# Edge preparation of a graph layer: transfers and checks in another order, and groups of rows normalized between copies

### What does this kernel compute?

```
def gnn(x, src, dst, W_l, b_l, W_r, gamma, beta):           # x: (6250, 256) float32, already layer-normalized
    msg_sum = segment_sum(x[src], dst, num_segments=6250)    # 200000 edges, sorted by dst
    deg = segment_sum(ones, dst, num_segments=6250)
    agg = msg_sum / maximum(deg, 1.0)[:, None]
    f = gelu(agg @ W_l.T + b_l + x @ W_r.T)
    f = (f - mean(f)) * rsqrt(var(f) + 1e-05) * gamma + beta
    return f + x

x = x + gnn(layernorm(x), src, dst, ...)
x = x + moe_ffn(layernorm(x), ...)    # 8 experts of 256 -> 1024 -> 256, top 1, capacity 977 rows each
```

### Which lines change?

SyncE's queue is put in another order: the first edges of the next partition and the first edge of every row of 200 are transferred before the constants that GpSimd makes, the table of room comes later, and of the eight code stores one comes before the constants' loads, four before the first group's stores, and three after the transfers of the starts. GpSimd makes the chunk constants before the room table. VectorE's check of the edge order, with the ranges, moves from ahead of the row search to behind the starts. The spread of the starts moves from before group 1 to after the copies of group 2, and the 18 code reads are cut in two times nine, after groups 3 and 4. ScalarE normalizes the tiles of group g + 1 between the copies of group g, from g = 1 on. GpSimd adds the bias of the products before that of the rows, and the products are stored before the rows. The lanes and keys are made before the last group's second piece is added. The clear of the sums is cut in seven, between the first tile's counts.

```diff
         CONSTS = 5 * 16
-        POOL_CONSTS = 10
+        SPREAD_GROUP = 2
+        CLEARS = 7
+        CHUNK_READS = {3: range(0, PER // 2), 4: range(PER // 2, PER)}
+        POOL_CONSTS, IDENT_MADE, THRESHOLDS_MADE = 10, 3, 2
...
             load_x(0)
-            sp.wait_ge(room_set, 1)
-            sp.dma_start(room_table.rearrange("(a n) -> a n", a=1), room_row).then_inc(room_stored, 16)
-            for k, row in enumerate((base_row, turn_row)):
-                sp.dma_start(chunk_table[k:k + 1, :], row).then_inc(chunk_stored, 16)
             sp.wait_ge(last_set, 1)
             sp.dma_start(next_first[0:EP - 1, :], edges[1:EP, 0:2]).then_inc(next_in, 16)
             load_x(1)
             sp.wait_ge(firsts_made, 1)
             sp.dma_start(first_table.rearrange("(p n) -> p n", p=EP), firsts[:, :]).then_inc(firsts_stored, 16)
-            for g in range(2, 4):
+            load_x(2)
+            sp.wait_ge(firsts_stored, 16)
+            sp.dma_start(firsts_wide, first_table.rearrange("(a n) -> a n", a=1).to_broadcast([P, EDGE_ROWS])
+                         ).then_inc(firsts_in, 16)
+            sp.wait_ge(chunk_set, 1)
+            for k, row in enumerate((base_row, turn_row)):
+                sp.dma_start(chunk_table[k:k + 1, :], row).then_inc(chunk_stored, 16)
+            sp.wait_ge(codes_made, 1)
+            for g in range(3, 6):
                 load_x(g)
-            sp.wait_ge(room_stored, 16)
-            sp.dma_start(room[:, :], room_table.rearrange("(p r) -> p r", p=P)).then_inc(room_in, 16)
+            sp.wait_ge(tail_cleared, 1)
+            sp.dma_start(rows[0:LAST, NT - 1, 0:D], x[(NT - 1) * P:N, :]).then_inc(x_in[6], 16)
+
+            def store_codes(k):
+                at = (k * COPY_ROWS + 1) * P - k * ALIGN
+                sp.dma_start(code_table.rearrange("r n -> (r n)")[at:at + E].rearrange("(p n) -> p n", p=EP),
+                             code_i.bitcast(I32)).then_inc(code_stored, 16)
+
+            store_codes(0)
+            sp.wait_ge(room_set, 1)
+            sp.dma_start(room_table.rearrange("(a n) -> a n", a=1), room_row).then_inc(room_stored, 16)
             sp.wait_ge(chunk_stored, 32)
             for k, at in enumerate((chunk_base, chunk_turn)):
                 sp.dma_start(at, chunk_table[k, :].rearrange("(p k) -> p k", p=P)).then_inc(chunk_const_in, 16)
-            sp.wait_ge(firsts_stored, 16)
-            sp.dma_start(firsts_wide, first_table.rearrange("(a n) -> a n", a=1).to_broadcast([P, EDGE_ROWS])
-                         ).then_inc(firsts_in, 16)
-            sp.wait_ge(codes_made, 1)
-            for g in range(4, 6):
-                load_x(g)
-            sp.wait_ge(tail_cleared, 1)
-            sp.dma_start(rows[0:LAST, NT - 1, 0:D], x[(NT - 1) * P:N, :]).then_inc(x_in[6], 16)
-            for k in range(SHIFTS):
-                at = (k * COPY_ROWS + 1) * P - k * ALIGN
-                sp.dma_start(code_table.rearrange("r n -> (r n)")[at:at + E].rearrange("(p n) -> p n", p=EP),
-                             code_i.bitcast(I32)).then_inc(code_stored, 16)
-
-            sp.wait_ge(ranges_found, 1)
-            sp.dma_start(range_table.rearrange("(p n) w -> p n w", p=EP), ranges[:, :, :]).then_inc(ranges_stored, 16)
-            sp.wait_ge(starts_found, 2)
-            sp.dma_start(start_table.rearrange("(p r) -> p r", p=P), starts[:, 0, :]).then_inc(starts_stored, 16)
-            sp.dma_start(load_table.rearrange("(p r) -> p r", p=P), starts[:, 1, :]).then_inc(loads_stored, 16)
-            sp.wait_ge(loads_stored, 16)
-            sp.dma_start(start_row, load_table[0:NCAP].rearrange("(a c) -> a c", a=1)).then_inc(starts_ready, 16)
-            sp.wait_ge(starts_stored, 16)
-            sp.dma_start(next_start[0:P - 1, :], start_table[1:1 + (P - 1) * ROUNDS].rearrange("(p r) -> p r", p=P - 1)
-                         ).then_inc(next_start_in, 16)
-
-
-            sp.wait_ge(chunk_row_made, len(RUNS) + 1)
-            sp.dma_start(chunk_table[2:3, :], chunk_row).then_inc(chunk_stored, 16)
-            sp.wait_ge(chunk_stored, 48)
-            sp.dma_start(chunk_in, chunk_table[2, :].rearrange("(p k) -> p k", p=P)).then_inc(chunk_in_in, 16)
+            sp.wait_ge(room_stored, 16)
+            sp.dma_start(room[:, :], room_table.rearrange("(p r) -> p r", p=P)).then_inc(room_in, 16)
+            for k in range(1, 5):
+                store_codes(k)
 
             start = [sp.alloc_register("sp_start")]
 
@@ -576,17 +567,48 @@
                 else:
                     sp.dma_start(xn_table[t0 * P:N, :], pieces[0:LAST, t0, 0:2 * D]).then_inc(xn_stored, 16)
 
-            store_xn(0)
-            for g, (t0, nt) in enumerate(GROUPS):
-                if g + 1 < len(GROUPS):
-                    store_xn(g + 1)
-                sp.wait_ge(r_biased, t0 + nt)
-                sp.dma_start(rows_table[:, t0:t0 + nt, :], rows[:, t0:t0 + nt, 0:D]).then_inc(rows_spilled, 16)
+            def store_res(g):
+                t0, nt = GROUPS[g]
                 for b, h0 in enumerate(range(0, nt, HALF)):
                     n = min(HALF, nt - h0)
                     sp.wait_ge(res_biased, t0 + h0 + n)
                     sp.dma_start(res_table[:, t0 + h0:t0 + h0 + n, :], res_stage[:, b, 0:n, :]).then_inc(res_spilled[b], 16)
-                if g == 2:
+
+            def store_rows(g):
+                t0, nt = GROUPS[g]
+                sp.wait_ge(r_biased, t0 + nt)
+                sp.dma_start(rows_table[:, t0:t0 + nt, :], rows[:, t0:t0 + nt, 0:D]).then_inc(rows_spilled, 16)
+
+            store_xn(0)
+            store_res(0)
+            store_rows(0)
+            store_xn(1)
+            store_res(1)
+
+            sp.wait_ge(starts_found, 2)
+            sp.dma_start(load_table.rearrange("(p r) -> p r", p=P), starts[:, 1, :]).then_inc(loads_stored, 16)
+            sp.dma_start(start_table.rearrange("(p r) -> p r", p=P), starts[:, 0, :]).then_inc(starts_stored, 16)
+            store_rows(1)
+            sp.wait_ge(loads_stored, 16)
+            sp.dma_start(start_row, load_table[0:NCAP].rearrange("(a c) -> a c", a=1)).then_inc(starts_ready, 16)
+            sp.wait_ge(starts_stored, 16)
+            sp.dma_start(next_start[0:P - 1, :], start_table[1:1 + (P - 1) * ROUNDS].rearrange("(p r) -> p r", p=P - 1)
+                         ).then_inc(next_start_in, 16)
+            for k in range(5, SHIFTS):
+                store_codes(k)
+            sp.wait_ge(ranges_found, 1)
+            sp.dma_start(range_table.rearrange("(p n) w -> p n w", p=EP), ranges[:, :, :]).then_inc(ranges_stored, 16)
+            for g in range(2, len(GROUPS)):
+                store_xn(g)
+                store_res(g)
+                if g == SPREAD_GROUP:
+
+                    sp.wait_ge(chunk_row_made, len(RUNS) + 1)
+                    sp.dma_start(chunk_table[2:3, :], chunk_row).then_inc(chunk_stored, 16)
+                    sp.wait_ge(chunk_stored, 48)
+                    sp.dma_start(chunk_in, chunk_table[2, :].rearrange("(p k) -> p k", p=P)).then_inc(chunk_in_in, 16)
+                store_rows(g)
+                if g == SPREAD_GROUP + 2:
                     sp.wait_ge(starts_ready, 16)
                     for u in range(3):
                         gather_ixs(u, 0)
...
 
+            own(nc.gpsimd.memset(gath_flat[0:1, 0:2 * P * PER], 0.0))
+            own.wait()
+            for g, n, c, at in RUNS:
+                for row, pattern, base in ((base_row, [[NT, n], [0, c]], NT * g), (turn_row, [[0, n], [P, c]], 0)):
+                    own(nc.gpsimd.iota(row[:, at:at + n * c].rearrange("p (n c) -> p n c", c=c), pattern, base=base,
+                                       channel_multiplier=0, allow_small_or_imprecise_dtypes=True))
+            own.wait()
+            nc.gpsimd.engine_nop().then_inc(chunk_set, 1)
+            own(nc.gpsimd.memset(ident[:, :], 0.0))
+            own.wait()
+            nc.gpsimd.affine_select(out=ident[:, :], in_=ident[:, :], compare_op=ALU.not_equal, fill=1.0, base=0,
+                                    pattern=[[-1, P]], channel_multiplier=1).then_inc(pool_consts, 1)
+            own(nc.gpsimd.memset(ones[:, :], 1.0))
+            own(nc.gpsimd.memset(ones16[:, :], 1.0))
+
             k = 0
             while k < ROUNDS * P:
                 c = CAPS[k] if k < NCAP else 0
@@ -681,22 +718,7 @@
                 own(nc.gpsimd.memset(room_row[:, k:k + n], float(P * c - (ALIGN - 1 if k < NG else 0))))
                 k += n
...
             own.wait()
-
-            own(nc.gpsimd.memset(gath_flat[0:1, 0:2 * P * PER], 0.0))
-            own.wait()
-            for g, n, c, at in RUNS:
-                for row, pattern, base in ((base_row, [[NT, n], [0, c]], NT * g), (turn_row, [[0, n], [P, c]], 0)):
-                    own(nc.gpsimd.iota(row[:, at:at + n * c].rearrange("p (n c) -> p n c", c=c), pattern, base=base,
-                                       channel_multiplier=0, allow_small_or_imprecise_dtypes=True))
-            own.wait()
```

(145 more changed lines are left out.)

### What does the profiler show before the change?

One profiled execution on the slowest core, in us unless ns is written; L12 is line 12 of the kernel. 1 busy time (PEld: TensorE's weight loads), 2 busy tenths in 40 slices (PEclk: granted clock), 3 DMA queues, 4 the chain that ended last, 5 costly groups with the idle time before them and its releaser, 6 DMA issues.

```text
span 1547.6 us, 23753 instructions
## 1 busy us (share of the span) xinstructions
PE 1270.2 (82%) x8529; PEld 1015.5 (66%) x8529; DVE 984.4 (64%) x2304; ACT 486.7 (31%) x1047; POOL 751.1 (49%) x658
## 2 busy tenths in 40 slices
PE   0126465899599999999899989982999999999995
PEld 0015344699489988888788878872567567657754
DVE  3786269999477776766766448785156357346436
ACT  0334452233133333333333355551321321231220
POOL 8243878788777887877777001444021012112112
PEclk9967679999899999999999997775999999999998
DMA  4636459322333323333333095233021230230200
GB/s 124 215 116 228 143 163 264 101 87 86 97 91 91 91 86 92 90 97 93 89 97 92 12 353 174 82 108 96 1 77 38 88 107 14 91 103 28 95 1 9
DMA packets 100161, 159.00 MB, mean 103 GB/s; under 512 B 19821, under 2 KB 77287, under 8 KB 99665
## 3 DMA queue, kind: packets, MB, share of 16 engines
q1 hardware_dynamic: 71492, 88.02, 17.0%
q0 software_dynamic: 27088, 68.62, 14.8%
q10 hardware_dynamic: 1472, 0.96, 0.3%
HBM read 106.26 MB, written 54.73 MB: 104 GB/s over the span
## 4 chain that ended last, share of the span: by engine, by line
PE 43%; POOL 29%; issue 10%; DVE 9%; SPq 4%; DMA 3%; ACT 2%; POOLq 0%; DVEq 0%; ACTq 0%
POOL gath L757 25%; PE pH L1019 14%; PE pR L1032 13%; DVE rows L1399 5%; PE pR L951 3%; SPq L540 2%; PE pT L809 2%; PE pR L828 2%; PE pG L971 2%; POOL gath L689 2%; PE pR L955 2%; PE pR L870 1%; PE pR L871 1%; DMA load_table<-starts 1%; DMA res_table<-gath 1%
## 5 line engine op out<-in xcount | busy, mean ns | idle before, releaser
L757 POOL DMA_INDIRECT gath<-xn_table,stage x422 | 501.5, 1188 | 131.5 <-issue 127.9
L870 PE MATMUL pR<-res,rows 128*128 128x257 f16 x1372 | 313.4, 273 | 0.7 <-DVE sums L1450 0.7
L871 PE MATMUL pR<-res,rows 128*128 128x256 f16 x1372 | 313.4, 272 | 0.0
L1399 DVE TENSOR_TENSOR rows<-key,rows 128x1568 f16<-128x1568 f16 (+1 forms) x275 | 265.4, 965 | 0.0
L795 POOL DMA_INDIRECT out_rows<-res,stage x64 | 71.6, 1118 | 397.5 <-DVE res L1672 349.4
L1399 DVE TENSOR_TENSOR rows<-lane,rows 128x1024 f16<-128x1024 f16 (+1 forms) x275 | 188.6, 686 | 10.0 <-PE pT L855 8.1
L1120 ACT ACTIVATE rows<-pH 128x392 f16<-128x392 f32 x223 | 101.1, 495 | 250.8 <-PE pH L855 248.1
L1120 ACT ACTIVATE rows<-pT 128x392 f16<-128x392 f32 x224 | 101.9, 498 | 185.5 <-PE pT L855 183.2
L870 PEld LDWEIGHTS pR<-res,rows 128*128 128x128 f16 x1372 | 133.3, 97 | 16.6 <-issue 1.1
L871 PEld LDWEIGHTS pR<-res,rows 128*128 128x128 f16 x1372 | 133.8, 98 | 13.9
L828 PE MATMUL pR<-sums,xT 128*128 128x256 f32 x196 | 64.0, 464 | 92.4 <-ACT xT L1092 92.4
(11 more groups left out here) (206 smaller groups left out, 1933.7 us busy)
## 6 DMA issues: line engine op xcount, KB each, us to landing
gath<-in_L_ffn_w SPq DMA_DIRECT2D x8, 1024.0 KB, 7.5
res<-in_L_ffn_w SPq DMA_DIRECT2D x8, 1024.0 KB, 7.4
slot_table<-fill SPq DMA_DIRECT2D x1, 7930.0 KB
stage<-slot_table SPq DMA_DIRECT2D x8, 910.0 KB
gath<-xn_table,stage POOLq DMA_INDIRECT x422, 3.0
code_table<-sums SPq DMA_DIRECT2D x8, 781.2 KB
rows<-in_x SPq DMA_DIRECT2D x6, 1024.0 KB, 9.7
xn_table<-res SPq DMA_DIRECT2D x6, 1024.0 KB
```

Of the source, the lines that this page charges most:

```text
L757: nc.gpsimd.indirect_dma_start(gath[:, (j % SLOTS) * COLS + k % COLS, 0:2 * D], None, xn_table, bass.IndirectOffsetOnAxis(ap=src_ix[:, k:k ...
L870: nc.tensor.matmul(pD[:, 0:CNT], of, pieces[:, h, D:D + CNT], start=first, stop=False)
L871: done = nc.tensor.matmul(pD[:, 0:D], of, pieces[:, h, 0:D], start=False, stop=last)
L1399: done = nc.vector.tensor_tensor(v.rearrange("p n (a b) -> p n a b", b=4), like[:, :].rearrange("p (a b) -> p a b", b=4).unsqueeze(1).to_b ...
```

### What were the times without the change?

| | before |
|---|---|
| time, median of 3 runs | 1543.99 us |
| lowest to highest | 1543.12 to 1546.56 us |
| profiled execution, its time and its span | 1549.32 us, 1547.6 us |
| TensorE busy | 1270.2 us (82%) |
| VectorE busy | 984.4 us (64%) |
| GpSimd busy | 751.1 us (49%) |
| ScalarE busy | 486.7 us (31%) |
| chain that ended last | PE 43%, POOL 29%, issue 10%, DVE 9%, SPq 4%, DMA 3% |

### What was predicted before the run?

The prediction took the preparation before the first one-hot as where the change acts, with unbroken gathers setting the pace behind it. Gains and loss netted 20 + 8 + 8 - 8 = 28 us, giving 1516 us, between 1496 and 1533.

### What happened to the run time?

| | before | after |
|---|---|---|
| time, median | 1545.28 us | 1529.41 us |
| lowest to highest | 1543.12 to 1546.68 us | 1526.89 to 1535.75 us |
| profiled execution, its time and its span | 1549.32 us, 1547.6 us | 1535.75 us, 1534.0 us |
| spread of the starts begins | 106.4 us | 128.5 us |
| start of the one-hots | 227.4 us | 213.4 us |

A forecast was written before the change was run, and what follows sets the result against it.

The forecast's parts named there:

- The end moves with the start of the one-hots: Behind the preparation, 422 gathers at 1188 ns plus 127.9 us of issue set the pace; the end follows gather and one-hot starts.
- 8 us of loss: Before the one-hots: spread waits for three late code stores, first gather follows the last group's late piece; about 8 us back.
- 18 us from an earlier row search: At the front, SyncE and VectorE no longer wait for the iotas and the order check moves: search some 18 us earlier.
- 20 us from the wait for the starts, taken away ahead of group 1: ScalarE's 20.52 us wait ahead of group 1 goes; overlaps the earlier row search, 20 us counted for both.
- 8 us from cutting the burst of code reads: The 15.67 us stall behind GpSimd's unbroken burst of 18 code reads shrinks to about half, since it is cut in two.
- 8 us from normalizing between copies: ScalarE's 4.04 us of normalizing a group fills gaps between copies, an estimated half hidden in each of four groups: 8 us.
- The clear of the sums in pieces: Clearing the sums in pieces gives nothing, as VectorE paces that stretch.

### Why was the prediction right in direction and range, and too large in size?

The forecast was 1516 us within 1496 to 1533, and faster with a chance of 0.89. The kernel takes 1529.4 us, 15.9 us less than before (ratio 0.9903, 0.9877 to 0.9929), against 28 us forecast.

**The main cause.** The one-hots start 14.0 us earlier, at 213.4 us, because SyncE's queue of transfers works earlier. In the kernel before it issues nothing from 2 to 31 us, while it waits for GpSimd's constants, and later holds the first groups' stores behind the starts and their waits, until 111.6 us. The kernel after has moved 20.6 MB by 110 us, the one before 16.4 MB. Two runs take this apart. With two loads of x, 2 MB, held back until the constants were made, the one-hots started 6.9 us later, with a time of 1534.3 us. With all eight code stores and the starts' transfers put back ahead of the stores of groups 0 and 1 they started 5.8 us later, and the time was 1535.1 us, a ratio of 0.9947. Each of these times is about 5 us above that of the kernel after, with intervals that overlap or just touch, so it is the profiles that carry them. Together the two make 12.7 of the 14.0 us, if they add up; no run puts both back at once, and the orders of the work on VectorE and GpSimd were not run alone. The late place of the spread alone, in the kernel before, gave nothing: 1544.0 us, a ratio of 0.9993.

**The end moves with the start of the one-hots: right, but the gathers don't quite go with it.** In the ten profiles the one-hots start between 201.7 and 228.9 us, and the span behind that is 1313.3 to 1320.6 us. Much of this scatter is one instruction: in eight profiles one of the 422 gathers takes 7.1 us, in the two with the shortest spans, 1313.3 and 1313.5 us, none does. Behind the last gather lie 691.5 to 694.4 us in all ten. The first gather moved by only 7.2 us (219.4 to 212.1 us) and the last by 13.5 us (853.2 to 839.7 us): the gathers of the kernel before had started 8 us ahead of the one-hots, and those of the kernel after 1.3 us ahead. So the later first gather, which the prediction counted within its 8 us of loss, cost nothing that shows at the end.

**18 us from an earlier row search: mis-sized, and worth little.** The search ended 7.4 us earlier (54.5 us instead of 61.9), because two VectorE instructions beside GpSimd's iotas took 8.45 and 8.21 us; beside the same iotas in the kernel before they took 0.99 and 2.15 us. The starts were found 5.8 us later than before, as the work of two groups stood ahead of them, with a stall of 7.78 us in it. The search does stand on the chain of waits, as GpSimd adds group 0's product bias behind its eight reads. But in a profile in which it ended 6.2 us earlier still, group 0's products were stored 6.2 us earlier and group 1's first copy came only 1.2 us earlier, since that store took 19.82 us to land instead of 14.80.

**20 us from the wait for the starts, taken away ahead of group 1: right in kind, and given back in part.** Group 1's first product copy came 39.8 us earlier. But the last three code stores stood behind the starts, the spread waited 18.63 us for them and began 22.1 us later than before; behind it lay 84.9 us instead of 121.0 us. The prediction had named these stores, with the late last piece, as 8 us of loss. With the first groups' stores put back behind the starts' transfers the one-hots came 5.8 us later, and not 20: that is what this order is worth, what it loses to the late code stores included. Moving the three stores to an earlier gap, behind the store of group 1's pieces, started the one-hots 6.1 us earlier, with a time of 1524.4 us, whose interval still touches that of the kernel after. Taking only the wait away started them 2.2 us earlier, because the products' store of group 2 stood behind the same 2.3 MB and made ScalarE wait 12.72 us instead.

**8 us from cutting the burst of code reads: wrong.** The wait behind the reads did not shrink, it moved: group 4, which had waited 15.67 us for a staging buffer, waits no longer, but group 5 waits 14.96 us and the last group 10.27 us instead of 5.07. With all 18 reads in one burst again group 5 waited 24.76 us, and the one-hots started at 213.8 us, as without it.

**8 us from normalizing between copies: wrong.** With the normalization back in blocks the one-hots started 1.2 us later. Ahead of the spread it saves 2.7 us, half of which went into a longer wait for the code stores, and behind it ScalarE is not what limits.

These last two terms, 16 us of the 28, are the step that failed: they were read as idle time of ScalarE, but from 144.6 us, nearly without a break, to 200.2 us the engine that sets the pace is GpSimd, with 18 reads and the biases of groups 3 to 6. That was tested: with its product bias left out for groups 3 to 6, the one-hots started 11.7 us earlier and the time was 1520.8 us. Interleaving ScalarE's work, or splitting GpSimd's reads, gave nothing there. What is left of the sum, 20 - 8 = 12 us, lies near the 14.0 us by which the one-hots moved, but that is in part luck: none of its terms was measured at its size, and the 6.9 us from loads of x that are issued earlier stand nowhere in it.

**The clear of the sums in pieces: forecast as nothing**, and the span behind the start of the one-hots, 1320.6 us against 1320.2 us, shows no gain. It was not run alone.

### What carries over to other kernels?

Before the idle times of several engines are added up, look for what the last of them waits for. Here most of these waits ended with a transfer of one queue: transfers issued earlier helped, and a wait that was taken away came back under another name. Find out which engine is busy without a break in the stretch that a change acts on; the two edits here that only rearranged the work, the cut of the reads and the interleaved normalization, moved the one-hots by 1.2 us at most. A table of one landmark, here the start of the one-hots, over all variants is a sharper measure than times that scatter by 5 us, if the same instruction is taken in every kernel.

### What did the runs show of the hardware?

VectorE can stand for several GpSimd instructions in a row. In the kernel after, an instruction of 128 x 8 float32, which takes 0.17 to 2.33 us at its five other places, took 7.78 us from 68.64 us on, beside GpSimd's additions from 67.29 us on, and ended within 0.1 us of the end of the last of these additions (76.38 us). The first conversion instruction (128 x 2304 int32) took 8.85 us beside GpSimd's biases and 4.08 us where the product bias was left out; its twin took 1.87 us. The Trainium skill, SBUF — State Buffer, section "SBUF: two separate sides", says that GpSimd and VectorE share one pair of ports, and that a GpSimd instruction and a VectorE one in a two-port mode (or with two SBUF inputs, against a GpSimd one that reads SBUF) keep each other out of it for a whole instruction. The trace agrees that VectorE stands while GpSimd works, though no row tells VectorE's mode, and it shows the wait of 7.78 us running on over the border between GpSimd instructions. Whether the 8.2 us beside the iotas are the same wait was not tested; beside the same iotas 0.98 to 2.15 us were seen too.

A store can take several times as long behind others. The store of group 0's products, next in the queue after four code stores and a store of pieces, landed 14.80 us after its issue; the median of the product stores in that kernel is 2.6 us. The Trainium skill, DMA: Bandwidth & Descriptors, section "Two DMAs through the same engine are not ordered", says that the descriptors of one queue on one engine start in order, though they are pipelined. The late landing fits this, but the rows here show only the issue and the landing of a whole transfer, and neither the start nor the end of a descriptor.
